# Attention of a graph and transformer kernel: four heads' pairs in four staged turns, against one prologue and one stream of 80 units

**Trace summary.** How to read it: one execution, slowest core, us unless ns; L and a number is a source line. 1 busy time by engine, 2 the same in 40 slices (tenths; PEclk the granted TensorE clock), 3 DMA queues, 4 the chain that set the end, 5 groups by cost and what they waited for, 6 DMA issues and landing times. The chain is left out here.

```text
span 4135.2 us, 49227 instructions
## 1 busy us (share of the span) xinstructions
PE 3159.7 (76%) x16638; PEld 2376.4 (57%) x16638; DVE 2141.7 (52%) x3886; ACT 1738.7 (42%) x3912; POOL 1234.6 (30%) x1414
## 2 busy tenths in 40 slices
PE   0216657999848882899998487888999889998498
PEld 0102225777636561467776366766777677775486
DVE  5105564666532112577776366555666556665333
ACT  0000005666513341544444265545666456663322
POOL 4775543555513332043331022211111111111300
PEclk6567778999968895899999599999999999999699
DMA  1225551000146883444431200000000000001312
GB/s 54 50 49 163 153 146 45 12 11 3 28 143 219 288 263 92 165 137 119 130 110 42 75 8 8 7 11 16 8 8 0 11 16 8 8 0 43 113 60 87
DMA packets 183356, 300.96 MB, mean 73 GB/s; under 512 B 27930, under 2 KB 105416, under 8 KB 179849
## 3 DMA queue, kind: packets, MB, share of 16 engines
q1 hardware_dynamic: 132745, 180.00, 13.1%
q0 software_dynamic: 50432, 118.74, 10.5%
HBM read 248.11 MB, written 50.18 MB: 72 GB/s over the span
## 5 line engine op out<-in xcount | busy, mean ns | idle before, releaser
L982 DVE TENSOR_TENSOR at_plo<-at_pt,at_phi 125x500 fp32r<-125x500 f32 (+1 forms) x864 | 483.5, 586 | 252.8 <-ACT at_phi L904 231.1
L904 ACT ACTIVATE at_phi<-at_pt 125x500 fp32r<-125x500 f32 (+1 forms) x864 | 444.4, 519 | 242.0 <-PE at_pt L825 222.8
L806 PE MATMUL at_ps<-at_kh,at_q 128*125 128x512 f32 (+6 forms) x896 | 373.0, 416 | 137.2 <-PEq L79 86.8
L825 PE MATMUL at_pt<-ident,at_p 125*125 125x125 f32 x2880 | 464.0, 277 | 14.4 <-DVE at_plo L982 10.2
L825 PEld LDWEIGHTS at_pt<-ident,at_p 125*125 125x125 f32 x2880 | 412.2, 189 | 91.7 <-DVE at_plo L982 41.6
L965 DVE TENSOR_REDUCE at_max<-at_ps 125x1 f32<-125x1250 f32 (+4 forms) x320 | 421.3, 1316 | 59.3 <-PE at_ps L806 56.6
L919 ACT ACTIVATE at_p<-at_ps,at_max 125x1250 f32<-125x1250 f32 (+4 forms) x320 | 382.2, 1194 | 124.9 <-DVE at_max L965 123.2
L765 POOL TENSOR_SCALAR at_diag<-ident,at_inv 125x125 f32<-125x125 f32 x320 | 192.9, 603 | 784.7 <-DVE at_inv L955 479.3
L1219 PE MATMUL g_ps<-g_got,g_hot 128*125 128x512 f32 x336 | 191.7, 722 | 182.6 <-DMA g_got<-support,g_edges 109.0
L1858 ACT ACTIVATE g_hot<-g_plain,g_edges 128x125 f32<-128x125 f32 x704 | 223.0, 388 | 253.8 <-PE g_pm L1842 232.8
L806 PE MATMUL at_ps<-at_kl,at_q 128*125 128x512 f32 (+6 forms) x896 | 326.6, 365 | 0.0
(11 more groups left out here) (286 smaller groups left out, 6087.0 us busy)
## 6 DMA issues: line engine op xcount, KB each, us to landing
w_ring<-in_L_ffn_w SPq DMA_DIRECT2D x128, 512.0 KB
ml_w<-in_mlp_w SPq DMA_DIRECT2D x64, 256.0 KB
h_edges<-em_both SPq DMA_DIRECT2D x11, 1024.0 KB
g_h<-h_edges SPq DMA_DIRECT2D x11, 1024.0 KB
y_moe<-mo_y POOLq DMA_DIRECT2D x64, 156.0 KB
x<-x_sb SPq DMA_DIRECT2D x3, 2500.0 KB
g_got<-nodes,g_edges POOLq DMA_INDIRECT x176
g_got<-support,g_edges POOLq DMA_INDIRECT x168
```

The source lines that it names most:

```text
L806: ins = pe.matmul(score[u % 2][0:TN, a:b], q_two[h][:, TN * i:TN * i + TN], k[:, a:b], start=(m == 0), stop=(m == 1))
L825: ins = pe.transpose(pturn[0:TN, g % 2, TN * (j % 4):TN * (j % 4) + TN], p[:, u % 2, TN * j:TN * j + TN], c.ident[0:TN, 0:TN])
L904: act.activation(p_hi[:, u // 2 % 2, 4 * n:4 * n + m, TN * (u % 2):TN * (u % 2) + TN], pturn[0:TN, g % 2, 0:TN * m].rearrange("p (a b) -> ...
L982: dve.tensor_tensor(p_lo[at], pturn[0:TN, g % 2, 0:TN * m].rearrange("p (a b) -> p a b", b=TN), p_hi[at].bitcast(F32), ALU.subtract).then_ ...
```

**Old kernel.**

- median of three runs: 4135.83 us (4134.49 to 4141.63)
- the profiled execution: 4136.94 us, span 4135.2 us
- TensorE busy: 3159.7 us (76%)
- VectorE, ScalarE, GpSimd busy: 2141.7, 1738.7, 1234.6 us
- mean granted TensorE clock: 0.873
- two attentions with their output projection: causal; spatial: 2357 to 2805 us; 2805 to 3312 us

**Reference program.**

```python
        # first layer, self attention
        scores = jnp.einsum('bqhd,bkhd->bhqk', q, k) * dh ** (-0.5)
        p = jax.nn.softmax(scores, axis=-1)
        attn_out = jnp.einsum('bhqk,bkhd->bqhd', p, v).reshape(B, S, H) @ wo
...
        # second layer: the expert of each of the two is picked at run time
        xn = _ln(x, norm_s_w, norm_s_b)
        spatial_out = _spatial_experts(xn, idx_s, sp_in_w, sp_in_b, sp_out_w, sp_out_b)
        xt = _ln(x, norm_t_w, norm_t_b)
        temporal_out = _temporal_experts(xt, idx_t, tq_w, tq_b, tk_w, tk_b, tv_w, tv_b, tp_w, tp_b)
        fused = _cross_mha(spatial_out, temporal_out, cross_in_w, cross_in_b, cross_out_w, cross_out_b)
```

**Modification.** Each attention is now a prologue and one stream. The prologue splits the source and the weights into high and low parts, projects keys, values and queries of all heads with three matmuls of the fast type in place of one fp32 matmul, and stores keys and queries in DRAM, from which they are loaded pair by pair. The stream runs all 80 units without a stage boundary. TensorE's order in a slot is first score piece, two sets of transposes, second and third score piece, most values, third transposes, remaining values; ScalarE's order is kept. Dividing by the row sums, before done by a matmul of a diagonal with ones and three copies per pair of units, goes by a DRAM round trip of the reciprocals and a GpSimd multiplication per 500 queries. The output projection uses the fast type with split operands; its weights are loaded during the stream, and its input bias is added there.

```diff
-def project_features(nc, c, src_t, w_d, bias_d, nout, dst_t, residual_t=None, pick=None):
...
+CHUNKS = [(0, 500), (500, 1000), (1000, N)]
+def attention(nc, c, q_src, kv_src, out_t, wq_d, wk_d, wv_d, bq_d, bk_d, scratch, causal=False, pick=None, send=None,
+              save=None, early=None):
...
+        def load_pair(eng, j, which, sem):
+            n = 0
+            top, low = slice(0, 64), slice(64, 128)
+            if "k" in which:
+                for h, r in enumerate((top, low)):
+                    for to in (top, low):
+                        eng.dma_start(k_hi[j % 2][h][to, :].bitcast(F32), k_d[0, j, r, :]).then_inc(sem, 16)
+                eng.dma_start(k_lo[j % 2][:, :].bitcast(F32), k_d[1, j, :, :]).then_inc(sem, 16)
+            if "q" in which:
+                for h, r in enumerate((top, low)):
+                    eng.dma_start(q_two[j % 2][h][r, :].bitcast(F32), q_d[0, j, r, :]).then_inc(sem, 16)
+                    eng.dma_start(q_two[j % 2][h][(low, top)[h], :].bitcast(F32), q_d[1, j, r, :]).then_inc(sem, 16)
+        with ExitStack() as first:
...
+            parts = [(kind, half) for kind in "kvq" for half in range(2)]
+            items = []
+            for ci, (kind, half) in enumerate(parts):
+                if kind == "v":
+                    items += [(ci, kind, half, t) for t in range(NT // 2)]
+                else:
+                    items += [(ci, kind, 2 * half + j, n) for n in range(3) for j in range(2)]
...
+                        s, r = COLS[n], rank[x] % RINGS
+                        dst = q_d if kind == "q" else k_d
+                        for m in range(2):
+                            sp.dma_start(dst[m, j, :, s], ring[:, r, m, 0:s.stop - s.start].bitcast(F32))\
+                                .then_inc(stored[r], 16)
...
+                @block.tensor
+                def _(pe):
...
+                        terms = [(a, b, k) for a, b in ((w_hi, s_hi), (w_hi, s_lo), (w_lo, s_hi)) for k in range(DC)]
+                        if kind == "v":
+                            for i in (2 * n, 2 * n + 1):
+                                for t, (a, b, k) in enumerate(terms):
+                                    ins = pe.matmul(bank[0:TN, x % 8, 256 * (i % 2):256 * (i % 2) + 256],
+                                                    b[:, k, TN * i:TN * i + TN], a[:, ci % 2, k, :],
+                                                    start=(t == 0), stop=(t == len(terms) - 1))
+                        else:
+                            s = COLS[n]
+                            for t, (a, b, k) in enumerate(terms):
+                                ins = pe.matmul(bank[:, x % 8, 0:s.stop - s.start], a[:, ci % 2, k, 128 * (j % 2):128 * (j % 2) + 128],
+                                                b[:, k, s], start=(t == 0), stop=(t == len(terms) - 1))
+                        ins.then_inc(summed, 1)
...
+                        act.activation(ring[:, r, 0, 0:m], bank[:, x % 8, 0:m], ACT.Identity,
+                                       bias=bias[:, (0 if kind == "q" else 1), j:j + 1]).then_inc(high, 1)
...
+                        dve.scalar_tensor_tensor(ring[:, r, 1, 0:m], bank[:, x % 8, 0:m],
+                                                 bias[:, (0 if kind == "q" else 1), j:j + 1],
+                                                 ring[:, r, 0, 0:m].bitcast(F32), ALU.add, ALU.subtract).then_inc(low, 1)
...
+        units = [(j, h, i) for j in range(PAIRS_) for m in range(0, NT, 2) for h in range(2) for i in (m, m + 1)]
...
+                    sp.wait_ge(inv_made, x + 1)
+                    a, b = n_units(j, k)
+                    n = TN * (b - a) // 2
+                    sp.dma_start(r_d[x, :, 0:n].rearrange("h (p i) -> p h i", p=TN),
+                                 inverse[:, a:b].rearrange("p (h i) -> p h i", h=2)).then_inc(inv_out, 16)
+                    sp.wait_ge(inv_out, 16 * (x + 1))
+                    if x >= 2:
+                        sp.wait_ge(scaled, x - 1)
+                    for h in range(2):
+                        sp.dma_start(inverse_all[64 * h:64 * h + 64, x % 2, 0:n], r_d[x, h:h + 1, 0:n].to_broadcast((64, n)))\
+                            .then_inc(inv_in[x % 2], 16)
...
+                def scale(x):
+                    j, k = norms[x]
+                    lo, hi = CHUNKS[k]
+                    pool.wait_ge(inv_in[x % 2], 32 * (x // 2 + 1))
+                    pool.wait_ge(added, NT * j + min(4 * k + 4, NT))
+                    dst = out_t[:, j, lo:hi].rearrange("q (i p) -> q i p", p=TN)
+                    by = inverse_all[:, x % 2, 0:hi - lo].rearrange("q (p i) -> q i p", p=TN)
+                    pool.tensor_tensor(dst, dst, by, ALU.mult).then_inc(scaled, 1)
...
+                def score_part(u, n):
+                    if not u < NU:
+                        return
+                    j, h, i = units[u]
+                    if u % UNITS == 0 and n == 0 and j >= 1:
+                        pe.wait_ge(kq_in[j % 2], 16 * 9 * ((j + 1) // 2))
+                    w = TN * keys[u]
+                    there = [(a, min(b, w)) for a, b in pieces[u % 2] if a < w]
+                    if n >= len(there):
+                        return
+                    a, b = there[n]
+                    if u >= 2 and n == 0:
+                        pe.wait_ge(exp_done, u - 1)
+                    if u >= 1 and a == (0 if u % 2 else 1024):
+                        pe.wait_ge(exp_done, u)
+                    r = slice(64 * h, 64 * h + 64)
+                    pe.matmul(score[u % 2][0:TN, a:b], q_two[j % 2][h][:, TN * i:TN * i + TN], k_hi[j % 2][h][:, a:b],
+                              start=True, stop=False)
+                    ins = pe.matmul(score[u % 2][0:TN, a:b], q_two[j % 2][h][r, TN * i:TN * i + TN], k_lo[j % 2][r, a:b],
+                                    start=False, stop=True)
+                    if n == len(there) - 1:
+                        ins.then_inc(scored, 1)
...
+                def duo_sum(q, half, piece):
+                    if not 0 <= q < NU // 2:
+                        return
+                    (j, h, _), u = units[2 * q], 2 * q + 1
+                    if half == 0 and piece == 0:
+                        pe.wait_ge(lo_done, upto(u + 1))
+                        if q >= 1:
+                            pe.wait_ge(added, q)
+                    src = (p_hi, p_lo)[half]
+                    cut = keys[u] * 7 // 10
+                    for t in (range(cut), range(cut, keys[u]))[piece]:
+                        ins = pe.matmul(pout[:, 0:2 * TN], v[:, t, 2 * j + h, :, :].rearrange("p a d -> p (a d)"),
+                                        src[:, q % 2, t, :], start=(half == 0 and t == 0),
+                                        stop=(half == 1 and t == keys[u] - 1))
+                    if half == 1 and piece == 1:
+                        ins.then_inc(pv_done, 1)
+                for s in range(NU + 4):
+                    score_part(s, 0)
+                    turn_part(s - 2, 0)
+                    turn_part(s - 2, 1)
+                    score_part(s, 1)
+                    score_part(s, 2)
+                    duo_sum((s - 4) // 2, s % 2, 0)
+                    turn_part(s - 2, 2)
+                    duo_sum((s - 4) // 2, s % 2, 1)
+            @block.scalar
+            def _(act):
...
+                for s in range(NU + 4):
+                    high_part(s - 2, 0)
+                    high_part(s - 2, 1)
+                    if 1 <= s <= NU:
+                        t = s - 1
+                        act.wait_ge(max_ready, t + 1)
+                        if t >= 2:
+                            act.wait_ge(turned, upto(t - 1))
+                        w = TN * keys[t]
+                        act.activation(p[:, t % 2, 0:w], score[t % 2][0:TN, 0:w], ACT.Exp,
+                                       bias=neg_max[:, t:t + 1], accum_out=total[:, t:t + 1]).then_inc(exp_done, 1)
+                    high_part(s - 2, 2)
+                    if s >= 5 and s % 2 == 1:
+                        q = (s - 5) // 2
+                        act.wait_ge(pv_done, q + 1)
+                        if q >= 2:
+                            act.wait_ge(added, q - 1)
+                        act.activation(lower[:, q % 2, :], pout[64:128, 0:2 * TN], ACT.Copy).then_inc(half_out, 1)
...
+                for s in range(NU + 4):
+                    if 1 <= s <= NU:
+                        u = s - 1
+                        w = TN * keys[u]
+                        dve.wait_ge(scored, u + 1)
...
+                        dve.tensor_reduce(neg_max[:, u:u + 1], score[u % 2][0:TN, 0:w], AX, ALU.max, negate=True)\
+                            .then_inc(max_ready, 1)
...
+                    for x, (j, k) in enumerate(norms):
+                        a, b = n_units(j, k)
+                        if b == u + 1:
+                            dve.wait_ge(exp_done, b)
```

(179 more changed lines are left out.)

598 lines of the change are left out of this document (281 added, 317 removed).

**Outcome.** The edit cost 22.0% of the run time.

The changed kernel took 5043.32 us (median of 9 runs, 5024.1 to 5067.05) against 4137.3 us: a ratio of 1.2197, 95% interval 1.2174 to 1.222. It is slower by 906 us; the prediction had the direction right and its range ended at 4480.

What follows compares the result with a forecast made beforehand. TensorE was taken to bound the full attentions before; afterwards its third score piece waits for the exponential. Three full attentions at +77 us (+230) and the causal one at -20 sum to +210: 4345 us, range 4190 to 4480.

Steps and rivals of the forecast that it cites:

- The order: Full attention's stream: third score piece waits for the previous unit's exponential, starts about 3.6 us in; slots 5.3, sometimes 5.6 us.
- The prologue and the output projection: Before and after a full attention's stream: estimated at 100 us for the prologue with loads and 34 for the projection.
- the causal gain: Causal attention: slots mean 3.5 us because short units wait less, 427 us against 448, entered as -20.
- A full one: Each of three full attentions: 80 slots of 5.4 us plus prologue, filling, draining and projection, 584 us against 507.
- The 64-row matmul: Score pairs in the stream: priced at 0.55 us from start of pair to transposes, no term for reading 64 rows.
- The clock: An idle TensorE may get a lower clock, as 0.91 against 0.95 in the causal stage; no time put in the sum.
- The other side: Stream: exponential early enough, no wait, slot 3.5 us, full attentions 432 us, causal 385, total 3850; faster given 0.17.

**Why the prediction of the time was wrong.**

The change made the kernel slower by 906 us, 4137 to 5043. The main cause is two parts of the attention's stream, each a loss by itself and more together than their sum: the new TensorE order in a slot, and the score matmul of the low keys, which now reads 64 rows. Medians in microseconds, in a table of runs:

| | low keys in 128 rows | low keys in 64 rows |
|---|---|---|
| kernel before, old order | 4136 | 4488 |
| kernel before, new order | 4575 | 5166 |
| rebuilt, old order | 3972 | 4300 |
| rebuilt, new order | 4464 | 5043 |

In the rebuilt kernel the order costs 492 us (4464 less 3972), the 64 rows 328 (4300 less 3972), and both together 251 more than their sum. The rest of the rebuild saves 165. So -165 + 492 + 328 + 251 = +906. The forecast, 4345 us, was 698 too low: it had the order in it, but neither the 328 nor the 251, and the kernel with the order alone was 119 above it.

**The order: right.** The prediction said that the third score piece waits for the previous unit's exponential, which ScalarE starts only after two splits of the same slot, and that values, moved behind that piece, no longer fill the wait. The trace shows it: TensorE idle for 1.35 us in a slot, ended by the exponential. The order taken alone into the old kernel started that piece 3.58 us into the slot (forecast 3.6) and gave slots of 5.29 and 5.86 us (forecast 5.3, at times 5.6; the longer one holds the diagonal matmuls that the change drops) and 4575 us in all.

**The prologue and the output projection: nearly right; the causal gain: not.** 103 us for the prologue and 36 for the projection, against 100 and 34. The causal attention with its projection was forecast at 427 us, a gain of 21 on 448; it took 459 with the 128 rows put back and the new order kept, a loss of 11, and 588 in the change itself. A full one took 603 with the 128 rows put back, forecast 584. That kernel, 4464 us, is the one that the prediction priced at 4345.

**The 64-row matmul: the step that failed.** The prediction took the score matmuls at the old kernel's price, 0.55 us a pair, since columns and count are the same. But in the traces the matmul over 64 rows between matmuls over 128 rows loses the overlap of its weight load: the load of the low keys starts 0.43 us after the high keys' load where it started 0.11 after it, and with the 64 rows alone in the old kernel a pair of 512-column score matmuls took 0.82 us for 0.55. Halving the rows saved nothing and cost 0.27 us a pair, 896 pairs in all, about 240 us. What the 64 rows cost beyond that goes with the clock: in the rebuilt kernel with the old order they took the causal attention from 398 to 526 us, its clock from 0.93 to 0.67. The Trainium skill, "TensorEngine Tiling (Array Packing)", Key Properties, says that a change of tiling mode drains TensorE; if a 64-row matmul counts as another mode, the late loads and the 0.27 us for the two changes of a pair fit that, but no run shows the drain itself.

**The clock: named, and far too small.** The prediction only mentioned that an idle TensorE may get a lower clock and put nothing for it into the sum. In the spatial attention's stream the granted clock was 0.71 on the mean, windows at 0.50 (1.2 GHz) beside windows at 1.00 (2.4 GHz). One slot took 8.95 us from a start at the low level and another 6.06 at the high one. What TensorE did in that stream: it waited for the exponential in each slot (0.82 and 1.35 us in these two) and lost the overlap of weight loads in its score pairs. Either alone left the spatial attention at 0.93 to 0.95.

This is where the 251 us beyond the sum arise, as slots at a fixed clock show. Slots of the rebuilt kernel's spatial stream that ran wholly at 2.4 GHz, from third score piece to third score piece, took on the mean 3.88 us with order and rows both put back (78 slots), 5.46 with only the 128 rows put back, so that the new order stays (65), 4.56 with only the order put back, so that the 64 rows stay (75), and 6.04 in the change itself (16). The order is thus worth 1.58 us and the 64 rows 0.68; added to 3.88 they make 6.14, so at full clock the two parts only add up. But the change had just 16 of 79 slots at full clock, and the mean of all was 7.57: 1.53 us more in 80 slots is about 120 us in one full attention. The stages say the same. The excess over the sum is 100 us in the spatial attention (761 - 603 - 522 + 464) and 1 in the causal one (588 - 459 - 526 + 398), whose clock was 0.67 with the 64 rows alone and 0.66 with both. In the old kernel with both parts the excess was 239 us, with the spatial attention's clock at 0.79. No run held the clock fixed, and why the two together bring it down is not shown.

The Trainium skill, "TensorE: Matmul & The Clock Gate", Part 1, says that the gate follows how busy TensorE has been. By the profile's busy share that does not order these stages: the causal attention of the rebuilt kernel with the old order and 64 rows was busy 489 of 526 us at a clock of 0.67, and with the new order and 128 rows 333 of 459 us at 0.89. The busy share counts modelled spans, and at a lower clock those grow (the first score matmul of the two slots took 0.63 us for 0.49), so it is in part a result of the clock. Why the causal stage falls with the 64 rows alone stays open.

**The other side.** Without the wait, the prediction had 3850 us. With order and rows both put back, the kernel took 3972: the sign was right, the gain smaller. A full attention took 464 us there for the forecast 432, the causal one 398 for 385. What was mis-sized is the slot, 3.88 us on the mean for the forecast 3.5. In the old kernel's last spatial turn slots without and with diagonal matmuls alternate, 3.68 and 3.97 us, so dropping those matmuls did not shorten the mean slot; what the rebuild gains lies outside the slots.

**What to carry to other kernels.**

When an in-order engine's list is reordered, find for each waiting item what stands behind it: independent work (here the values) belongs ahead of the item whose releaser ends last, not behind it. A matmul of the same columns over fewer rows is not free where its neighbours use all rows; look at the weight loads, and at start to start times instead of durations. Two losses that each left the clock of a full attention at 0.93 or more brought it to 0.75 together, so change such things one at a time, and look at the granted clock of each stage.

**What the runs showed of the hardware.**

A score pair of 512 columns went from 0.55 to 0.82 us when its second matmul read 64 rows for 128, in the old kernel with nothing else changed. In the causal attention that edit alone took the granted clock from 0.91 to 0.77 and the stage from 448 to 546 us; in the spatial attention, over the same edit, the clock stayed at 0.93 for 0.95. In the rebuilt kernel's spatial stream the order and the 64 rows only added up in slots that ran wholly at 2.4 GHz (6.04 us, 6.14 by the sum); what they cost beyond the sum lies in the slots that did not.
